# Score sums in four slots, the pair table stored in parts, and GpSimd's index reads and loop rewritten

**Profile.** How to read it: one execution, slowest core, us unless ns; L and a number is a source line. 1 busy time by engine, 2 the same in 40 slices (tenths; PEclk the granted TensorE clock), 3 DMA queues, 4 the chain that set the end, 5 groups by cost and what they waited for, 6 DMA issues and landing times.

```text
span 908.8 us, 19677 instructions
## 1 busy us (share of the span) xinstructions
PE 734.3 (81%) x7433; PEld 289.2 (32%) x7433; DVE 881.1 (97%) x292; ACT 646.5 (71%) x1713; POOL 817.6 (90%) x350
## 2 busy tenths in 40 slices
PE   3777888888788897888889888789887877988983
PEld 1222333333333333333333333333333333333331
DVE  5879899999999999999999999999999999999997
ACT  2448577687776778777767777777777767778676
POOL 5878899999999999999999999999999999999981
PEclk9969899999999999999999999999999999999997
DMA  7999632122112212212211221221221121122530
GB/s 47 103 221 194 142 51 39 22 41 40 30 34 40 34 27 40 41 26 38 41 27 34 40 38 27 40 40 21 40 41 30 34 40 30 31 40 41 170 74 15
DMA packets 40396, 47.92 MB, mean 53 GB/s; under 512 B 19305, under 2 KB 32194, under 8 KB 40386
## 3 DMA queue, kind: packets, MB, share of 16 engines
q0 software_dynamic: 9984, 25.36, 18.3%
q1 hardware_dynamic: 30402, 22.43, 11.8%
HBM read 42.96 MB, written 17.48 MB: 67 GB/s over the span
## 4 chain that ended last, share of the span: by engine, by line
DVE 58%; issue 29%; DMA 5%; POOL 3%; PE 2%; SPq 1%; DVEq 1%; ACT 1%
DVE pairs L378 58%; DMA gathered<-_L_rec_person_embed_dram,near_persons 3%; DMA sum_rows<-sums 2%; PE score L473 1%; POOL pairs L314 1%; SPq L220 1%; POOL gathered L293 1%; DVEq L383 0%; DVEq L373 0%; POOL firsts L299 0%; DVE all_sums L401 0%; SPq L232 0%; PE members L454 0%; DMA raw_rows<-in_r_group_dram 0%; PE score L466 0%
## 5 line engine op out<-in xcount | busy, mean ns | idle before, releaser
L378 DVE TENSOR_TENSOR pairs<-members,ringed 128x3008 f32<-128x3008 f32 (+3 forms) x256 | 862.7, 3445 | 16.6 <-ACT ringed L537 9.8
L314 POOL TENSOR_TENSOR pairs<-ringed 128x2256 f32<-128x2256 f32 (+3 forms) x128 | 609.9, 4784 | 10.9 <-ACT ringed L537 6.3
L473 PE MATMUL score<-pairs,weights 128*32 128x376 f32 x6144 | 553.4, 507 | 55.0 <-ACT gates L562 43.6
L473 PEld LDWEIGHTS score<-pairs,weights 128*32 128x32 f32 x6144 | 191.7, 114 | 337.4 <-issue 313.2
L578 ACT ACTIVATE hidden<-score,bias 128x1128 f32<-128x1128 f32 x127 | 152.6, 1202 | 132.5 <-PE score L473 112.9
L544 ACT ACTIVATE pairs<-ringed 128x47 f32<-128x47 f32 x1024 | 244.6, 330 | 0.0
L454 PE MATMUL members<-ident,gathered 128*128 128x128 f32 (+1 forms) x512 | 130.1, 306 | 101.0 <-DVE pairs L378 85.3
L293 POOL DMA_INDIRECT gathered<-table,near_persons x168 | 161.0, 958 | 42.6 <-issue 39.9
L454 PEld LDWEIGHTS members<-ident,gathered 128*128 128x128 f32 (+1 forms) x512 | 71.4, 139 | 225.9 <-issue 99.6
L580 ACT COPY sums<-score 128x1128 f32<-128x1128 f32 x127 | 138.9, 1093 | 0.0
L562 ACT ACTIVATE gates<-score,bias 128x1128 f32<-128x1128 f32 x31 | 37.2, 1201 | 94.2 <-PE score L466 94.2
(11 more groups left out here) (50 smaller groups left out, 28.0 us busy)
## 6 DMA issues: line engine op xcount, KB each, us to landing
table<-_L_rec_person_embed_dram SPq DMA_DIRECT2D x12, 1040.0 KB
gathered<-table,near_persons POOLq DMA_INDIRECT x168, 3.7
sum_rows<-sums SPq DMA_DIRECT2D x124, 17.6 KB
gate_rows<-gates SPq DMA_DIRECT2D x31, 70.5 KB
all_gates<-gate_rows SPq DMA_DIRECT2D x1, 1692.0 KB, 8.4
all_sums<-sum_rows SPq DMA_DIRECT2D x1, 1692.0 KB, 12.1
all_gates<-gate_rows SPq DMA_DIRECT2D x1, 493.5 KB, 4.5
all_sums<-sum_rows SPq DMA_DIRECT2D x1, 493.5 KB, 6.0
```

What stands on the lines that cost most here:

```text
L314: nc.gpsimd.tensor_tensor(rows_of(q % 2, k0, ROWS + 1 - k0), repeated(ringed[:, q, :, 1:G], ROWS + 1 - k0), ring_from(q, k0, ROWS + 1 - k0 ...
L378: nc.vector.tensor_tensor(rows_of(q % 2, k0, nk), repeated(here[:, :, 1:G], nk), ring_from(q, k0, nk), ALU.mult).then_inc(done, 1)
L473: last = nc.tensor.matmul(score[CT * t:CT * (t + 1), q % 2, s, 0:SEG], weights[:, c, :], pairs[:, q % 2, c, t, s * SEG:(s + 1) * SEG], sta ...
```

**Old kernel.**

| what | value |
|---|---|
| time, median of 3 runs | 916.76 us (916.06 to 925.92) |
| the profiled execution: time, span | 910.58 us, 908.8 us |
| VectorE busy | 881.1 us, 97% of the span |
| GpSimd busy | 817.6 us, 90% |
| TensorE matmul busy | 734.3 us, 81% |
| ScalarE busy | 646.5 us, 71% |
| granted TensorE clock, mean | 0.955 |
| chain that ended last | VectorE 58%, "issue" 29%, DMA 5%, GpSimd 3% |

**Reference program.**

```python
B, G, D, HID = (512, 48, 256, 30)
first = jnp.sum(first_embed[group][..., 0], axis=1)
v = person_embed[group]                      # B x 48 x 256, gathered rows
iu, ju = np.triu_indices(G, k=1)             # 1128 pairs of members
e = v[:, iu, :] * v[:, ju, :]
h = jax.nn.sigmoid(jnp.einsum('bpd,dh->bph', e, W1) + b1)
a = jax.nn.sigmoid(jnp.einsum('bph,ho->bpo', h, W2) + b2)[..., 0]
a_hat = jax.nn.softmax(a, axis=1)
second = jnp.einsum('bpd,bp,d->b', e, a_hat, p)
return jax.nn.sigmoid(first + second) * 2.0 - 1.0
```

**Patch.**

- `sums` has four slots in place of two, one for each quad of a step, and a semaphore for each. ScalarE writes a slot once the store of the same quad of the step before has landed; before, it waited for the store of two quads earlier.
- The store of `line_pairs` into `table` is taken from the front of SyncE's program, ahead of its wait for the first gathers, and made in four parts, one ahead of each quad's sums in the second step.
- GpSimd's loop over steps 3 to 30 is written out. Its gathers read their indices from `person_idx` itself; ScalarE's copies of them to `near_persons`, with their semaphore, go, as does the memset of the columns beyond the end.
- In the first three steps VectorE takes 19 rows in each quad, where it took 18, 18, 18 and 19; GpSimd takes 4 instead of 5 in three quads of four.

```diff
 
     ROWS_DVE = (16, 17, 17, 17)
-    ROWS_DVE_EARLY = (18, 18, 18, 19)
+    ROWS_DVE_EARLY = (19, 19, 19, 19)
     ROWS_DVE_LAST = (16, 16, 16, 16)
     EARLY_STEPS = 3
...
     COPY = PERSONS // (COPIES * DMA_ENGINES) * DMA_ENGINES
     REST = PERSONS - COPIES * COPY
-    TABLE_DMAS = COPIES + 6
+    PAIR_PARTS = STEP_QUADS
+    PAIR_STEP = 1
+    TABLE_DMAS = COPIES + 5 + PAIR_PARTS
     COPY_STEPS = -(-(COPIES - COPIES_AHEAD) // STEP_QUADS)
     FG = B // P
...
         rows_of_persons = sb("rows_of_persons", [IH, 2, P])
         rows_of_firsts = sb("rows_of_firsts", [IH, 2, P])
-        person_idx = sb("person_idx", [P, TILE_ROWS + GT], I32)
+        person_idx = sb("person_idx", [P, TILE_ROWS], I32)
         first_idx = sb("first_idx", [P, EARLY_TILES], I32)
         from_end = sb("from_end", [P, TILE_ROWS], I32)
-        near_persons = sb("near_persons", [P, 2, GT], I32)
         lines = sb("lines", [LINES, 2, LINE])
         line_pairs = sb("line_pairs", [LINES, LINE, 2])
...
         pairs = sb("pairs", [P, 2, CH, QB, PAIRS])
         hidden = sb("hidden", [P, STEP_QUADS, PAIRS])
-        sums = sb("sums", [P, 2, PAIRS])
+        sums = sb("sums", [P, STEP_QUADS, PAIRS])
         gates = sb("gates", [P, PAIRS])
         all_sums = sb("all_sums", [P, FG, PAIRS])
...
         s_gates = sem("s_gates")
         s_gates_read = sem("s_gates_read")
-        s_sumout = [sem("s_sumout0"), sem("s_sumout1")]
+        s_sumout = [sem(f"s_sumout{q}") for q in range(STEP_QUADS)]
         s_gateout = sem("s_gateout")
         s_last_score = sem("s_last_score")
...
                                  first_embed[LINED - c:FIRSTS - c, :], allow_slow_non_contiguous=True).then_inc(s_table, 16)
                 sp.wait_ge(s_line_pairs, 1)
-                sp.dma_start(table[0:LINED, D:D + 2].rearrange("(k j) a -> k j a", j=LINE),
-                             line_pairs[:, :, :]).then_inc(s_table, 16)
+
+                def pairs_to_table(k):
+                    js = slice(k * LINE // PAIR_PARTS, (k + 1) * LINE // PAIR_PARTS)
+                    sp.dma_start(table[0:LINED, D:D + 2].rearrange("(k j) a -> k j a", j=LINE)[:, js, :],
+                                 line_pairs[:, js, :]).then_inc(s_table, 16)
 
                 for slot in range(2):
...
                     sp.wait_ge(s_gateout, 16 * steps_done)
                     for s in s_sumout:
-                        sp.wait_ge(s, 16 * steps_done * STEP_QUADS // 2)
+                        sp.wait_ge(s, 16 * steps_done)
                     for place, rows in pieces:
                         sp.dma_start(place, rows).then_inc(s_early, 16)
...
                         if k < COPIES:
                             copy_to_table(k)
+                        if is_step(n, PAIR_STEP):
+                            pairs_to_table(q)
                         sp.wait_ge(s_read, quads_to(n, q))
                         if is_last(n):
...
                         else:
                             place = sum_rows[bass.ds(STEP_B * n + QB * q, QB), :]
-                        sp.dma_start(place, sums[0:P:CT, q % 2, :]).then_inc(s_sumout[q % 2], 16)
+                        sp.dma_start(place, sums[0:P:CT, q, :]).then_inc(s_sumout[q], 16)
                     if not is_last(n):
                         sp.wait_ge(s_gates_read, n + 1)
...
                                         base=0, pattern=[[-1, P]], channel_multiplier=1).then_inc(s_ident, 1)
 
-                def gather(slot, source, width):
+                def gather(o, source, width):
+                    slot = o % 2
                     for j in range(GT):
                         nc.gpsimd.indirect_dma_start(
                             gathered[:, slot, j, 0:width], None, source[:, :],
-                            bass.IndirectOffsetOnAxis(ap=near_persons[:, slot, j:j + 1], axis=0)).then_inc(s_gath[slot], 16)
+                            bass.IndirectOffsetOnAxis(ap=person_idx[:, GT * o + j:GT * o + j + 1], axis=0)).then_inc(s_gath[slot], 16)
 
                 def gather_firsts(tiles):
...
                             bass.IndirectOffsetOnAxis(ap=first_idx[:, j:j + 1], axis=0)).then_inc(s_first, 16)
 
-                pool.wait_ge(s_near, 1)
+                pool.wait_ge(s_idx, 1)
                 gather(0, person_embed, D)
                 gather(1, person_embed, D)
...
                         multiply(n, q)
                         if q % 2:
-                            gather(q // 2, person_embed, D)
+                            gather(2 * (n + 1) + q // 2, person_embed, D)
                         more = min(FIRSTS_WITH_QUAD[q % 2], EARLY_TILES - tile)
                         gather_firsts(range(tile, tile + more))
...
 
                 pool.wait_ge(s_table, 16 * TABLE_DMAS)
-                with pool.Fori(EARLY_STEPS, STEPS - 1) as n:
+                for n in range(EARLY_STEPS, STEPS - 1):
                     for q in range(STEP_QUADS):
                         multiply(n, q)
                         if q % 2:
-                            gather(q // 2, table, D + 2)
+                            gather(2 * (n + 1) + q // 2, table, D + 2)
                 for q in range(STEP_QUADS):
                     multiply(STEPS - 1, q)
...
                 link(nc.vector.tensor_scalar(rows_neg[:, :, :], rows_in[:, :, :], 0.0, None, ALU.is_lt))
                 bounded(rows_of_persons[:, :, :], PERSONS).then_inc(s_rows_ready, 1)
-                nc.vector.memset(person_idx[:, TILE_ROWS:], 0)
                 nc.vector.memset(gathered[:, :, :, D:D + 2], 0.0)
                 dve.wait_ge(s_rowsT, 1)
...
             def _(act):
 
-                def next_persons(slot, o):
-                    return nc.scalar.copy(near_persons[:, slot, :], person_idx[:, bass.ds(GT * o, GT)])
-
                 def ring_quad(n, q):
 
...
                         slot, o = q // 2, 2 * n + q // 2
                         nc.scalar.copy(firsts_table[:, bass.ds(GT * o, GT), :], gathered[:, slot, :, D:D + 2]).then_inc(s_tabled, 1)
-                        if not (slot == 1 and is_last(n)):
-                            next_persons(slot, o + 2)
                     if not is_first(n):
                         act.wait_ge(s_edve, STEP_QUADS * (n - 1) + q + 1)
...
                     last.then_inc(s_eact, 1)
 
-                act.wait_ge(s_idx, 1)
-                next_persons(0, 0)
-                next_persons(1, 1).then_inc(s_near, 1)
                 for q in range(2):
                     ring_quad(0, q)
...
                         if is_last_quad(n, q):
                             continue
-                        if not (is_first(n) and q < 2):
-                            act.wait_ge(s_sumout[q % 2], 32 * n + 16 * (q // 2))
+                        if not is_first(n):
+                            act.wait_ge(s_sumout[q], 16 * n)
                         act.wait_ge(s_score, quads_to(n, q))
                         scores = score[:, q % 2, :, 0:SEG]
                         nc.scalar.activation(hidden[:, q, :].rearrange("p (s w) -> p s w", s=SEGS), scores, ACT.Sigmoid,
                                              bias=bias1[:, :])
-                        nc.scalar.copy(sums[:, q % 2, :].rearrange("p (s w) -> p s w", s=SEGS), scores).then_inc(s_read, 1)
+                        nc.scalar.copy(sums[:, q, :].rearrange("p (s w) -> p s w", s=SEGS), scores).then_inc(s_read, 1)
                         if not beyond(n, q + 2):
                             zero_row(*after)
...
```

More of the change, by code:

```diff
@@ L126, in group_scores_program @@
                                                                   sem("s_items"), sem("s_by_group"))
-        s_near = sem("s_near")
         s_members = sem("s_members")
@@ L169, in is_first, with is_step @@
             return isinstance(n, int) and n == 0
+        def is_step(n, m):
+            return isinstance(n, int) and n == m
         def is_last(n):
@@ L406, in _ @@
                 biggest(0, FG - 1)
-                dve.wait_ge(s_sumout[1], 32 * STEPS - 16)
+                dve.wait_ge(s_sumout[STEP_QUADS - 1], 16 * (STEPS - 1))
                 dve.wait_ge(s_last_hidden, SEGS)
-                nc.vector.tensor_copy(sums[:, 1, :].rearrange("p (s w) -> p s w", s=SEGS), score[:, 1, :, 0:SEG]).then_inc(s_read, 1)
+                nc.vector.tensor_copy(sums[:, STEP_QUADS - 1, :].rearrange("p (s w) -> p s w", s=SEGS), score[:, 1, :, 0:SEG]).then_inc(s_read, 1)
                 dve.wait_ge(s_firstsT, 1)
@@ L418, in _ @@
                 for s in s_sumout:
-                    dve.wait_ge(s, 16 * STEPS * STEP_QUADS // 2)
+                    dve.wait_ge(s, 16 * STEPS)
                 dve.wait_ge(s_by_group, 16)
```

**Outcome.** The kernel now needs 0.65% more time.

The changed kernel takes 920.46 us (median of 20 runs, 915.08 to 935.48) beside 914.25 us for the kernel before (also 20 runs): a ratio of 1.0065, interval 1.0042 to 1.0088. It is slower by about 6 us. The profiled executions say the same: the span goes from 908.8 to 915.2 us.

A forecast was written before the change was run, and what follows sets the result against it. VectorE was taken to bound the kernel from the fourth step on, leaving gains only earlier: 5.9 + 2.3 + 0.5 - 3.5, about 5 us, gave 911.5 us, between 906 and 919 us.

The forecast's parts named there:

- 4.5 us of idle time left as it was: Early steps: VectorE's remaining idle time, ending on TensorE's scores, kept because the moved pieces crowd later gathers; 4.5 us.
- a late table: GpSimd's wait ahead of the fourth step: if the table comes late, most of the 5 us is handed back.
- VectorE's nine rows: First three steps: nine more rows on VectorE at 0.39 us each cost 3.5 us.
- The wait of 5.90 us behind the stores of sums: Early steps: VectorE's wait on ScalarE's ring copy, held by a 15.75 us store; four slots remove 5.90 us.
- the 2.34 us behind the first gathers: Early steps: VectorE's wait after gathers taking 12.97 us beside the 8-byte pieces; moving that store removes 2.34 us.
- The window behind the early steps: From the fourth step on: VectorE busy 336.00 of 336 us, GpSimd 316.35 us of work; the change gains nothing there.
- the rival in which loading GpSimd's instructions makes it the bound, at 928 us: Written-out GpSimd program: 2 us more in each of 28 steps, ending near 928 us; slower by over 1% given 0.09.
- the spare time: GpSimd's slack beside VectorE behind the early steps: 20 us in some 12 steps, 1.6 us a step.
- The start: Kernel start: reading the indices in place takes perhaps 0.5 us off.

**Why the prediction was wrong.**

The forecast was 911.5 us, a gain of 5 us; the change lost about 6 us (ratio 1.0065, 1.0042 to 1.0088), so even the sign was missed.

**The main cause.** The pair store, 12,496 pieces of 8 bytes, was moved from the idle start into the second step, where SyncE's queue also has to send out the table's copies. The instruction behind each of its four parts held that queue 5 to 8 us, where such instructions had held it 0.5 to 0.6 us in that step. The last two copies, which stand behind the parts, went out at 109.73 and 110.97 us, and GpSimd, which needs the whole table for its fourth step, stood 15.4 us until 124.74 us; VectorE lost 12.35 us by it. With the store put back whole at the front, all else as changed, the last copies went out at 94.93 and 97.04 us, that wait was 1.4 us, and the kernel took 906.25 us, 0.63% less than before (0.37 to 0.89%). With the store alone moved, in the kernel before, it took 919.75 us, 0.62% more than before (0.33 to 0.91%). So the move by itself costs as much as the whole change lost, and in the changed kernel it also took away what the rest had won.

**The step that failed.** The forecast knew that the pieces crowd transfers: it had the first gathers at 12.97 us beside them. It charged this in the second step to the gathers alone, 4.5 us of idle time left as it was, and named a late table only as something that might hand back the gain: the sum had no term for it, and it measured 12.35 us of VectorE's time. It did not follow SyncE's queue in order: the copies, the sums, the gates and the parts leave by one queue, and the third step's two copies are the last in it. Nor did it ask when the table was ready before. That trace had GpSimd starting the fourth step at 116.80 us without a wait, but its last copies had gone out at 103.21 and 105.33 us, only some 11 us ahead. A change that brings GpSimd to that point 7.4 us sooner (109.39 against 116.80 us) needs the table sooner, and this one made it later. Even with the store back at the front GpSimd waited 1.4 us there. The gain and the loss were not two terms of a sum: what was won ahead of the wait was lost in it when the table came later.

**The terms that were right.** VectorE's nine rows are 3.3 us of work against a forecast 3.5. The wait of 5.90 us behind the stores of sums went, as did the 2.34 us behind the first gathers; in the changed kernel VectorE was idle just once between 15 and 122 us, for 3.40 us. That they went for the reasons forecast is not shown. The four slots were not needed for the first: with the store alone moved, and still two slots, VectorE worked without a wait from 46.43 to 89.99 us, past the place where the 5.90 us had stood (later waits, of 3.19 and 6.44 us, did end on ScalarE's ring copies there). And moving the store was not needed for the second: with the store whole at the front and all else as changed, the 2.34 us were gone too. The window behind the early steps did not change, so there neither the written-out loop nor the indices read in place cost GpSimd anything (316.41 us of work in 336 us, against 316.35), and the rival in which loading GpSimd's instructions makes it the bound, at 928 us, did not occur. (Its sum left out the forecast's own gain: 0.4 us beyond the spare time in each of 28 steps is 11 us, which from 911.5 us makes about 923.)

**The terms that were off.** The start was to give 0.5 us. GpSimd's first gather was issued 0.49 us sooner (5.54 against 6.03 us), but VectorE's first product began at 15.03 us, against 15.09 before. In the other profiled runs it began between 14.53 and 15.02 us, at 14.59 in one that read the indices the old way, so no gain from the indices is shown. The wait that remained, 3.40 us where 4.5 were kept, was near in size for the wrong reason: it followed a gather issued at 27.84 us that took 14.20 us, beside copies that now start at 17.14 us, and no piece of the pair store was under way then. With two more copies sent ahead the wait there grew from 3.40 to 6.19 us; with the pair store in front, which holds the copies back, it was gone.

**The rows were no part of the loss.** With the old rows back, and all else changed, the kernel took 918.37 us, a ratio of 1.0072 to before (1.0048 to 1.0096), and GpSimd's fourth step began at 125.23 us. VectorE had 3.3 us less to do and was idle 3.8 us more: 5.3 us in the third step, where it had not waited, and 1.4 us less in the fourth (10.97 against 12.35 us). What the rows cost when the table is in time, no run shows.

**Order in the queue, and work on the DMA engines.** With four copies ahead instead of two, and the parts still in the second step, GpSimd had no wait for the table and the kernel took 909.22 us, 0.37% less than before (0.12 to 0.61%). GpSimd came to the table 6.6 us later there, but the table was ready by 115.98 us, at least 8.8 us sooner than in the changed kernel. So the late table came of the copies that stood behind the parts. The parts are also dear on the DMA engines. The queue rows for SyncE's transfers between 60 and 116 us (packets, MB, share of the 16 engines), before and then changed, have six copies issued in each:

```profile
q1 hardware_dynamic: 8413, 8.64, 73.0%
```

```profile
q1 hardware_dynamic: 17113, 4.82, 64.9%
```

Nearly the same share of the engines' time moved a little over half of the bytes, in twice as many packets. The Trainium skill, "DMA: Bandwidth & Descriptors", section "Specifications", asks for at least 512 bytes in a transfer to reach the line rate. These rows agree, with a mean packet of 282 bytes (4.82 MB by 17,113) against 1,027 before.

What the pieces cost can be estimated from the kernel before, where the store ran at the start: between 12 and 32 us SyncE's queue moved 12,512 packets and only 0.10 MB in 76.7% of the sixteen engines' time. That is about 20 ns of one engine for a piece of 8 bytes, against about 78 ns for a packet of 1,027 bytes between 60 and 116 us, and about 15 us of all sixteen engines for the whole store. The last copies went out 14 to 15 us later with the parts in the second step than with the store in front. The two sizes fit, but that the one makes the other is not shown.

What no run here separates: how much of the 5 to 8 us holds of the queue comes from the parts' pieces still being worked off, and how much from the copies beside them. In the run with the pair store in front, the second step's stores of sums were held 3.4 to 7.1 us as well, beside copies alone, but its copies only 0.5 to 1.9 us; there SyncE caught up before the second step's gates.

**What to carry to other kernels.**

Before moving a transfer, follow the queue that it moves into to the last item that something waits for, and set the time at which that item lands beside the time at which its reader will come after the change, not before it. A store of many tiny pieces belongs where its queue is otherwise idle, however much room there seems to be between the compute's stores; its kilobytes are no measure of its price. Gains ahead of a common wait do not add up with a delay of what is waited for: here the move alone lost 0.62%, the rest alone won 0.63%, and together they lost 0.65%.

**What the runs showed of the hardware.**

A DMA instruction on SyncE can hold its queue far longer than its own work: storing 17.6 KB of sums took the queue 0.53 us in the second step before, and 8.30 us behind one of the parts, 24.4 KB in 8-byte pieces. And copies of about 1 MB slow a gather as much as the tiny pieces did: the gather issued at 27.84 us beside the copies took 14.20 us, the first one beside the pieces 12.97 us, and the one ahead of both 4.21 us (issued at 8.46 us in the changed kernel).
